# A 256-step recurrence with a feed-forward layer worked into it: the Hadamard transform moved from the down weights to the activations

**Profiler page.** How to read it: one execution, slowest core, us unless ns; L and a number is a source line. 1 busy time by engine, 2 the same in 40 slices (tenths; PEclk the granted TensorE clock), 3 DMA queues, 4 the chain that set the end, 5 groups by cost and what they waited for, 6 DMA issues and landing times. The chain is left out here.

```text
span 1286.2 us, 83068 instructions; the slowest of 8 cores (1258.7 to 1286.2 us)
## 1 busy us (share of the span) xinstructions
PE 1220.1 (95%) x30947; PEld 1052.8 (82%) x30947; DVE 1195.7 (93%) x12548; ACT 584.8 (45%) x4663; POOL 500.0 (39%) x2362
## 2 busy tenths in 40 slices
PE   8989999999999998999999999999999997799898
PEld 5878888888888887899999999899999974466675
DVE  6989999999999999999999999999999985677797
ACT  4434444444444443444444444444444433576563
POOL 2434444444444444444444444444444451011100
PEclk9999999999999999999999999999999999555599
DMA  4120000000000002000000000000000001950000
GB/s 121 51 85 18 18 18 19 20 19 21 21 21 21 21 21 72 5 5 5 5 5 5 5 5 5 5 5 5 6 5 5 5 6 45 290 191 2 2 1 17
DMA packets 14951, 38.64 MB, mean 30 GB/s; under 512 B 3664, under 2 KB 10576, under 8 KB 13776
## 3 DMA queue, kind: packets, MB, share of 16 engines
q1 hardware_dynamic: 14544, 33.32, 8.6%
HBM read 30.70 MB, written 2.62 MB: 26 GB/s over the span
## 5 line engine op out<-in xcount | busy, mean ns | idle before, releaser
L203 PE MATMUL osc_state<-osc_Tl,osc_CW 128*128 128x48 f16 x16384 | 615.7, 184 | 30.1 <-issue 5.8
L203 PEld LDWEIGHTS osc_state<-osc_Tl,osc_CW 128*128 128x128 f16 x16384 | 505.8, 96 | 119.9 <-DVE osc_Tl L554 100.6
L364 ACT ACTIVATE osc_T<-osc_state 128x2 f32<-128x2 f32 x2046 | 328.9, 172 | 581.8 <-PE osc_state L208 581.8
L236 PE MATMUL osc_main<-osc_Th,osc_CW 128*128 128x64 f16 x8192 | 377.4, 193 | 3.8 <-DVE osc_CW L441 3.8
L208 PE MATMUL osc_state<-osc_phi,osc_ID 128*128 128x2 f16 x2048 | 330.8, 171 | 3.2 <-DVE osc_phi L563 1.7
L367 ACT ACTIVATE osc_square<-osc_state 128x2 f32<-128x2 f32 x2046 | 323.7, 167 | 0.0
L554 DVE TENSOR_TENSOR osc_Tl<-osc_T,osc_Th 128x2 f16<-128x2 f32 x2048 | 316.4, 159 | 7.6 <-ACT osc_T L364 7.2
L236 PEld LDWEIGHTS osc_main<-osc_Th,osc_CW 128*128 128x128 f16 x8192 | 312.3, 97 | 4.9 <-DVE osc_CW L441 4.3
L559 DVE SCALAR_TENSOR_TENSOR osc_cube<-osc_square,osc_state 128x2 f32<-128x2 f32 x1536 | 224.4, 148 | 0.0
L208 PEld LDWEIGHTS osc_state<-osc_phi,osc_ID 128*128 128x128 f16 x2048 | 196.2, 96 | 7.5 <-DVE osc_phi L563 3.2
L567 DVE SCALAR_TENSOR_TENSOR osc_R<-osc_state,osc_R 128x4 f32<-128x4 f32 x1536 | 186.0, 152 | 0.0
(11 more groups left out here) (181 smaller groups left out, 2097.7 us busy)
## 6 DMA issues: line engine op xcount, KB each, us to landing
stage<-w_up SPq DMA_DIRECT2D x16, 512.0 KB, 3.9
RU<-moe_up SPq DMA_DIRECT2D x4, 2048.0 KB, 23.2
RD<-moe_down SPq DMA_DIRECT2D x1, 4096.0 KB, 41.9
RD<-w_down SPq DMA_DIRECT2D x1, 3072.0 KB, 16.4
qk<-qkv_qkp SPq DMA_DIRECT2D x16, 128.0 KB, 2.4
RD<-coup SPq DMA_DIRECT2D x1, 1024.0 KB, 7.0
RD<-w_down SPq DMA_DIRECT2D x1, 1024.0 KB, 11.2
wst<-w_qkv SPq DMA_DIRECT2D x1, 768.0 KB, 8.5
```

What stands on the lines that cost most here:

```text
L203: return pe.matmul(state[:, 2 * par + m // 2, o:o + WARM], CW[:, 0, k, m * P:(m + 1) * P], Tl[:, par, k:k + 1].to_broadcast([P, WARM]), st ...
L236: ins = pe.matmul(main_ps[:, m * LANE:m * LANE + 64], CW[:, wp, k, m * P:(m + 1) * P], Th[:, t % 2, k:k + 1].to_broadcast([P, 64]), start= ...
L364: act.activation(T[:, 1 + t % 2 if s == 0 else 0, half[h]], source(h), ACT.Tanh, scale=unit).then_inc(tanh_ready, 1)
```

**Starting point.**

| | before |
|---|---|
| median of 3 runs | 1288.44 us (1288.11 to 1289.21) |
| the profiled execution | 1287.98 us; span of its slowest core 1286.2 us |
| spans of the 8 cores | 1258.7 to 1286.2 us |
| mean granted TensorE clock of the cores | 0.947 to 0.984 |
| TensorE matmul, busy | 1220.1 us (95%) |
| VectorE, busy | 1195.7 us (93%) |
| ScalarE, busy | 584.8 us (45%) |
| GpSimd, busy | 500.0 us (39%) |

**Computes.**

```python
def _derivative(q, p, drive, coupling, bias):
    dq = q - q ** 3 / 3.0 - p + drive + jnp.tanh(q) @ coupling.T + bias
    dp = EPSILON * (q + ALPHA - BETA * p)
    return (dq, dp)
# four evaluations of it (Runge-Kutta) make one step; 256 steps, each from the one before

def _L0_ffn_ref(x, W1, W2, W3):
    up_gate = jnp.einsum('bsd,hd->bsh', x, W1)
    up_lin = jnp.einsum('bsd,hd->bsh', x, W3)
    hidden = jax.nn.silu(up_gate) * up_lin
    hidden = fwht(hidden)          # Hadamard transform over the 2048 units, 1/sqrt(2048)
    return jnp.einsum('bsh,dh->bsd', hidden, W2)

x = x + _L0_ffn_ref(_L0_cond_ref(cond, cond, x, ...), W1, W2, W3)
x = x + _L1_ffn_ref(_L1_cond_ref(x, cond, ...), ...)   # attention, then experts
```

**Change tried.**

- The four-level butterfly over the 16 chunks is made on the hidden activations (`level_early`, `level_late`, `last_level`), for 128 tokens, then 64, in the recurrence, and for the last 64 in `ffn`. The 256 instructions on the down weights go; the down weights are loaded in 16 pieces of 256 KB and split right after loading.
- Attention's weights, router and mask are loaded earlier and prepared by ScalarE and VectorE inside the recurrence; GpSimd's `prepare` goes from `ffn`.
- VectorE has no bulk piece in stage 0 any more: `spare` is called in stages 1 and 2 alone.
- The matmuls on zeros inside the recurrence go (those before it stay), the main product's tiles are 48 columns wide instead of 64, and its 32 tiles are spread 4, 14, 14 over the stages instead of 6, 14, 12.
- In `ffn` all 16 chunks are projected first, then transformed and multiplied in four batches.

```diff
-WARM = 48
+TILE = 48
-MAIN = (0, 6, 20, 32)
+MAIN = (0, 4, 18, 32)
...
-                    ins = pe.matmul(main_ps[:, m * LANE:m * LANE + 64], CW[:, wp, k, m * P:(m + 1) * P],
-                                    Th[:, t % 2, k:k + 1].to_broadcast([P, 64]), start=(n == 0),
+                    ins = pe.matmul(main_ps[:, m * LANE:m * LANE + TILE], CW[:, wp, k, m * P:(m + 1) * P],
+                                    Th[:, t % 2, k:k + 1].to_broadcast([P, TILE]), start=(n == 0),
...
             def fill_first(t):
-                n, at = gate_at(t)
-                c, phase = divmod(t - DOWN_FIRST, GATE_EVERY)
-                if 0 <= c < HC and phase == 0:
-                    down_early(c, 0, 2)
-                elif n is not None and n < HC and at:
-                    project_early(n, 8 * at - 4, 8 * at)
-                elif n is not None and n >= HC and at == 1:
-                    project_early(n, 8, 16)
-                else:
-                    warm_up(256, t)
+                n, at = gate_job(t)
+                if n is not None:
+                    project(n, 8 * at, 8 * at + 4)
+                j, first, last = down_at(t, 0)
+                if j is not None:
+                    down_early(j, first, last)
+                n, at = late_job(t, 0)
+                if n is not None:
+                    project(n, 8 * at, 8 * at + 8)
...
             def fill_last(t):
-                else:
-                    warm_up(384, t)
-                    warm_up(256, t)
...
-            def butterfly():
-                cols = RD[:, :, group * COLS:(group + 1) * COLS]
-                src = cols if lev == 0 else level[:, (lev + 1) % 2]
-                dst = cols if lev == LEVELS - 1 else level[:, lev % 2]
-                dve.tensor_tensor(dst.rearrange("p (i x) n -> p i x n", x=2)[:, :, minus], src[:, 0:HC // 2], src[:, HC // 2:HC],
+            def level_early(lev, a, minus):
+                if lev == 0:
+                    dve.wait_ge(hf_ready, a + 2)
+                else:
+                    dve.wait_ge(level_own, own.level)
+                src, dst, far = HF[lev % 2], HF[1 - lev % 2], 1 << lev
+                dve.tensor_tensor(dst[:, a + far * minus], src[:, a], src[:, a + far],
                                   ALU.subtract if minus else ALU.add).then_inc(level_own, 1)
...
             def spare(t, s):
-                if s == 0 and early_end and at_end == 0:
-                    hidden(n_end)
-                elif s < 2 and t >= 4 and own.level < BUTTERFLY * GROUPS:
-                    butterfly()
+                n, (j, at) = gated_job(t), mix_at(t)
+                if s == 1 and 0 <= t - DOWN_FIRST < HC * PARTS:
+                    split_down_low(*piece(t, DOWN_FIRST, HC * PARTS))
+                elif s == 1 and 0 <= t - PREP_FIRST < 25:
+                    prepare_low(t - PREP_FIRST)
+                elif s == 2 and 0 <= t - UP_FIRST < 2 * HC * PARTS:
+                    split_up_low(*piece(t, UP_FIRST, 2 * HC * PARTS))
+                elif n is not None and s == 1:
+                    gate(n)
+                elif n is not None:
+                    hidden(n)
...
                 seed(0, cubic[:], part[:])
-                spare(t, 0)
...
 def ffn
-            for i in range(HC + 4):
-                if i < HC:
-                    project(i)
-                if 2 <= i < HC + 2:
-                    transform(i - 2)
-                if i >= 4:
-                    down(i - 4)
+            for i in range(HC):
+                project(i)
+            transform(0)
+            transform(1)
+            for b in range(4):
+                down(b)
+                if b < 2:
+                    transform(b + 2)
...
-        @block.gpsimd
-        def _(pool):
-            prepare(pool)
...
             def prefetch(eng):
-                first = FIRST_GROUPS * COLS
-                eng.dma_start(RD[:, :, 0:first], d["w_down"][:, :, 0:first]).then_inc(l0_down, 16)
+                def load_down(c):
+                    if c >= 2:
+                        eng.wait_ge(wd_lo, PARTS * (c - 1))
+                    eng.dma_start(stage_down[:, c % 2], d["w_down"][:, c]).then_inc(l0_down[c % 2], 16)
...
                 for hc in range(2, HC):
                     eng.wait_ge(wu_lo, 8 * (hc - 1))
                     load_up(hc)
-                    if hc == 2:
-                        eng.dma_start(RD[:, :, first:D], d["w_down"][:, :, first:D]).then_inc(l0_down, 16)
+                    for c in (2 * hc - 1, 2 * hc):
+                        if c < HC:
+                            load_down(c)
+                    if hc == 8:
+                        eng.dma_start(wst[:], d["w_qkv"]).then_inc(in_att, 16)
...
```

More of the change, by code:

```diff
@@ new lines, with gate_job, late_job @@
+JOBS = HC + HC // 2
+LATE_FIRST = (194, 200, 207)
+LATE_DENSE = 214
+MIX_EARLY, MIX_LATE = 186, 234
+HAD_SCALE = 4 * H ** -0.5
+def gate_job(t):
+    n, at = divmod(t - GATE_FIRST, GATE_EVERY)
+    return (n, at) if 0 <= n < HC else (None, None)
+def late_job(t, stage):
+    if stage == 0:
+        for m, first in enumerate(LATE_FIRST):
+            if 0 <= t - first < 6:
+                return HC + m, t - first
+        m, at = divmod(t - LATE_DENSE - 1, 3)
+        at = 2 * at + 1
+    else:
+        m, at = divmod(t - LATE_DENSE, 3)
+        at = 2 * at
+    return (HC + 3 + m, at) if 0 <= m < 5 else (None, None)
@@ new lines, in gated_job, with mix_place, mix_at @@
+def gated_job(t):
+    n, at = divmod(t - GATE_FIRST, GATE_EVERY)
+    if at == 0 and 1 <= n <= HC:
+        return n - 1
+    n, at = late_job(t, 0)
+    return n if at == 5 else None
+def mix_place(t):
+    if t < MIX_EARLY or gated_job(t) is not None:
+        return -1
+    return t - MIX_EARLY - sum(t > first + 5 for first in LATE_FIRST)
+def mix_at(t):
+    if t >= MIX_LATE:
+        j, at = divmod(t - MIX_LATE, 3)
+        return (HC // 2 + j, at) if j < HC // 4 else (None, None)
+    j, at = divmod(mix_place(t), 3)
+    return (j, at) if 0 <= j < HC // 2 else (None, None)
@@ new lines, in down_at, with early_levels @@
+def down_at(t, stage):
+    j, at = divmod(mix_place(t), 3)
+    if stage == 0:
+        j, first, last = j - 1, (3, 8, 11)[at], (4, 9, 12)[at]
+    else:
+        j, first, last = (j - 1, j - 1, j)[at], (4, 9, 0)[at], (8, 11, 3)[at]
+    return (j, first, last) if 0 <= j < HC // 2 and t < MIX_LATE else (None, 0, 0)
+def early_levels():
+    at, free = {}, 0
+    for i in range(HC // 2):
+        free = max(free, 8 * i + 4)
+        ops = [(0, 2 * i, minus) for minus in range(2)]
+        if i % 2:
+            ops += [(1, 2 * i - 2 + a, minus) for a in range(2) for minus in range(2)]
+        if i % 4 == 3:
+            ops += [(2, 2 * i - 6 + a, minus) for a in range(4) for minus in range(2)]
+        for n, op in enumerate(ops):
+            at[free + n] = op
+        free += len(ops)
+    return at
@@ L95, in oscillator, with block_of @@
         DrS = sb("DrS", [P, 2, S, DC], F16)
-        coupS = RD[:, :, D - P:D]
-        Dr = RD[:, :, D - P - S * DC // HC:D - P].rearrange("p a (t k) -> p a t k", k=DC)
+        coupS = flat[:, 0:DC * D]
+        Dr = flat[:, DC * D:DC * D + S * DC].rearrange("p (t k) -> p t k", k=DC)
+        at = 0
+        def block_of(units):
+            nonlocal at
+            at += units * P
+            return flat[:, at - units * P:at].rearrange("p (u n) -> p u n", n=P)
+        HF = [block_of(HC), block_of(HC)]
+        HL = [block_of(HC // 2), block_of(HC // 2)]
         CW = sb("CW", [P, 2, DC, D], F16)
@@ L150, in bank_half, with piece, columns, job_bank @@
             return state[:, 2 * par + h, :].rearrange("p (m n) -> p m n", n=LANE)[:, 0:2, 0]
[L152 to L179, removed]
+        def piece(t, first, pieces):
+            n = t - first
+            return divmod(n, PARTS) if 0 <= n < pieces else (None, None)
+        def columns(quarter):
+            return slice(quarter * P, quarter * P + P)
+        def job_bank(n):
+            return had_ps if n < HC and n % 2 else gu_ps
+        def top(j, side):
+            return HF[0][:, j + side * HC // 2] if j < HC // 2 else HL[0][:, j - HC // 2 + side * HC // 4]
+        def mixed_pair(j, part):
+            if j < HC // 2:
+                return mix0[:, j:HC:HC // 2, part]
+            j -= HC // 2
+            return mixL[:].rearrange("p (x u c) h n -> p x u c h n", x=2, c=2)[:, :, j, :, part, 0:LATER - EARLY]
+        def mixed_unit(j, side, part):
+            if j < HC // 2:
+                return mix0[:, j + side * HC // 2, part]
+            u = 2 * (j - HC // 2) + side * HC // 2
+            return mixL[:, u:u + 2, part, 0:LATER - EARLY]
+        def in_halves(j, x):
+            return x if j < HC // 2 else x.rearrange("p (c n) -> p c n", c=2)
         half = [slice(0, 2), slice(2, 4)]
@@ L246, in couple_main, with kick, project @@
                     ins.then_inc(main_ready, 1)
[L248 to L255, removed]
+            def kick():
```

(217 more changed lines are left out.)

342 lines of the change are left out of this document (140 added, 202 removed).

**Outcome.** Run time went down by 1.6%.

| | before | after |
|---|---|---|
| median | 1288.28 us (4 runs, 1287.81 to 1289.21) | 1266.19 us (4 runs, 1265.89 to 1270.36) |
| spans of the 8 cores in the profile | 1258.7 to 1286.2 us | 1241.1 to 1268.6 us |
| recurrence, first to last write of `osc_M` (255 times), median of the cores | 1024.2 us | 1000.5 us |
| of it, the first 128 steps | 525.2 us | 505.5 us |
| of it, the rest | 499.0 us | 495.1 us |

The ratio is 0.9837, with a 95% interval of 0.9812 to 0.9863: the change saved 22.1 us. The profiled execution after took 1270.36 us, the longest of the four; its slowest core is core 3.

What follows compares the result with a forecast made beforehand. VectorE's stream of small instructions was taken to set the recurrence's pace over 256 strictly ordered steps. The terms summed as 1288 - 16.6 - 2 - 4 - 4 + 4 + 1, about 1266 us, range 1254 to 1280 us.

Steps and rivals of the forecast that it cites:

- The step: Recurrence: the 256 butterfly instructions, two a step from step 4, cost 128 steps 0.13 us each; removal gives -16.6 us.
- Sixteen later steps with a piece in stage 0: Recurrence: sixteen steps with the hidden product in stage 0 were to give another -2 us.
- longer runs of down products in stage 0: Recurrence, stage 0: longer runs of down products were to add about 1 us.
- Big loads that stop the recurrence: Recurrence: 256 KB pieces and earlier preparation of attention's weights win back perhaps half of some 8 us, -4 us.
- The feed-forward block: Feed-forward block: -4 us for GpSimd's preparation gone and +4 us for the butterfly over all units.
- GpSimd's work gone: Feed-forward block: GpSimd's preparation goes, and with it stretched VectorE instructions, -4 us.
- the butterfly across all units: Feed-forward block: it stands between last projection and first down product, so those products no longer overlap, +4 us.
- The clock as the way to the other side: Recurrence: without filler matmuls the clock could drop, costing some 77 us, about 1343 us; chance of slower 0.15.

**Why the time came out as predicted, and which step of the prediction missed.**

**The main cause.** The kernel is 22.1 us faster (1288.28 to 1266.19 us) mainly because VectorE no longer has a 128x128 piece in stage 0 of the recurrence's first 128 steps. With one such piece put back there, all other work the same, the kernel took 1281.69 us, 15.5 us more, and the steps 4.045 us; without it they take 3.916 us. The trace says why the place matters: stage 0 has VectorE's longest list, whose last instruction (the seed) starts 0.05 us behind the tanh that the next difference waits for. A piece of 0.28 us behind the seed moves that difference from 0.21 to 0.33 us behind the start of the tanh. In stages 1 and 2 the same piece begins ahead of the tanh and is over in time.

**The step, predicted 0.13 us on 128 steps, -16.6 us.** Right: 0.129 us, 16.5 us.

**Sixteen later steps with a piece in stage 0, predicted -2 us, and longer runs of down products in stage 0, +1 us.** The first is right: in the kernel before these sixteen steps were 0.11 to 0.15 us longer than their neighbours, 1.9 us together, and in the kernel after they are not. The second did not show: steps with down products were as long as those without. The steps from 128 on gave back 3.9 us in all (499.0 to 495.1 us in the median of the cores): these 1.9 us, 0.4 us by the last three of the 128 steps above, and 1.6 us that neither term names. These came from single steps 0.2 to 0.35 us longer than the rest, ten in the kernel before and six after; on the slowest core VectorE waits 0.2 to 0.3 us for nothing that the profile shows in all of these but one. Eight of the ten also went when the kernel before had only its big early load cut into pieces. Their cause stayed open.

**Big loads that stop the recurrence, predicted -4 us, half of some 8 us.** The size was about right: the stops took 6.6 us in the median of the cores before and 3.4 us after (8.9 and 2.9 us on the slowest). The mechanism was right for one of them. In the kernel before, the slowest core lost 5.8 us in steps 11 and 12, beside a 3 MB load, with the DMA engines 95% busy and TensorE waiting 3.41 us for nothing that the program shows. With that load cut into six pieces of 512 KB, and nothing else changed, this stop went and the kernel before took 1279.23 instead of 1287.79 us. But TensorE stopped beside smaller loads too. With only the big load cut, a second stop near 490 us grew from 1.9 to 3.7 us in the median of the cores, and the kernel after stops near 260 and 470 us, for up to 3.6 us on a core, beside loads of at most 768 KB. One such wait in the kernel after, core 4:

```profile
262.08 0.20 PE L288 MATMUL osc_state<-osc_Tl,osc_CW 128*128 128x48 f16 x1 [2.43 <-issue]
```

What TensorE waited for stays argued, as no run changed that alone. The DMA records of the traces speak for its own instructions: all 49 such waits longer than 0.85 us, in the recurrences of the six kernels profiled here, ended 1.2 to 1.6 us after the end of a 16 KB packet on the queue that the page lists as "q8 instruction", while such packets come some 4.7 us apart where nothing stops. The Trainium skill's page "Runtime: NRT & Kernel Launch", section "Instruction fetch mechanics", says that each engine's sequencer fetches its program in 16 KiB blocks over a DMA queue of its own, and calls the cost mostly hidden. The trace agrees on the blocks; if the fetch was the cause, its cost beside the 3 MB load was not hidden but 3.41 us.

**The feed-forward block, predicted 0 us (-4 for GpSimd's work gone, +4 for the butterfly across all units).** This step failed: the block went from 27.3 to 34.0 us, +6.7 us. The second term was too small. It counted the down products that no longer overlap with projections, and left out that the butterfly itself, some 28 VectorE instructions, stands in TensorE's way: with three of four levels left out the block took 29.0 us, so they cost 5.0 us. Where the clock was high, 2.7 us of it lay between the projections and 1.7 us ahead of the first transform; the remaining 0.6 us was not separated from changes of the clock. The clock is the other part that the term left out: in the block's first 3.3 us it was 0.52 on the slowest core, and behind the 3.7 us gap twelve down products took 4.16 instead of 2.75 us; all down products took 12.3 to 13.3 us on the cores, and 11.0 us on three cores of the run without the levels, where the clock was 1.00 throughout them. The first term was probably too large: in the kernel before, TensorE's waits for VectorE in this block add up to 3.2 us, less than the 4 us that were to come back. What GpSimd's absence gave by itself was not tried.

**The clock as the way to the other side, 77 us.** It did not happen: but for short stretches behind the stops, the recurrence runs at the high level (2.4 GHz) without the matmuls on zeros. With these put back and the main tiles 64 columns wide again the kernel took 1268.94 us, the same within its interval, with steps of 3.92 us. Within that interval they neither cost nor gave time there. The 77 us were also priced too high. The 0.46 us that the price of 1.8 us a step was worked out from is the time of sixteen weight loads, and a step that ran mostly at the low level (mean granted clock 0.54, behind a stop, the big load cut) took 5.25 instead of 4.04 us, 1.2 us more. The Trainium skill's page "TensorE: Matmul & The Clock Gate", section "What's actually happening", says that the clock depends on how busy TensorE has been and has two levels. By that alone, fewer columns a step may have cost the high level, and the trace shows that they did not.

**The sum.** That the predicted 1266 us and the measured 1266.19 us agree within a microsecond is in part luck, as the terms do not agree so well. In the profiled executions the slowest core's recurrence gave 25.9 us where 21.6 were predicted, the feed-forward block took 6.6 us where 0 was predicted, and the attention and expert blocks, at half clock for four of the page's slices in both (not six, as said ahead of the prediction), 1.1 us more. With 0.6 us more ahead of the recurrence that makes 17.6 us between these two executions, not 22.1: the one after, at 1270.36 us, was the longest of its four.

**What to carry to other kernels.**

In a chain of short dependent stages, what a piece of filling work costs is set by its place: put it where the engine that it occupies would wait anyway, and leave free the stage whose own list ends just as its next input arrives; here 0.28 us of work cost 0.13 us a step in one stage, and steps with such pieces in two other stages were as short as steps without (3.92 us). Moving a transform from weights to activations takes it off the preparation but puts it between two products: count its instructions in the waits of the engine behind it, not in their busy time. And when a program of tens of thousands of instructions runs beside its loads, cut a load of megabytes into pieces: six of 512 KB, one at a time, brought no stop of that kind. TensorE still stopped beside loads of up to 768 KB that started together, so spacing these out may be worth a try; no run here did it.

**What the runs showed of the hardware.**

- A 3 MB load beside the recurrence stopped TensorE for 3.41 us on a wait that no semaphore explains; six loads of 512 KB in its place did not. Beside loads of up to 768 KB that started within a few us of each other it still stopped, for up to 3.14 us.
- In the DMA records of all six kernels, each of the 49 such waits longer than 0.85 us ended 1.2 to 1.6 us after the end of a 16 KB packet on the instruction queue q8.
- The granted clock was 1.00 from 230 to 430 us of the recurrence with the matmuls on zeros gone and TensorE busy for 176 of 200 us instead of 192. It did fall behind the stops (0.60 from 475 to 480 us on core 4), and right behind the recurrence: the last step has no main product, the engine then idled for 0.95 us, and on seven of the eight cores the first 3.3 us of the projections ran at 0.50 to 0.57. Windows of core 3, the kernel after:

```profile
230.00:430.00 200.00, 176.46 (x5510) 163.47 (x5509) 199.39 (x2386) 93.80 (x894) 95.03 (x460) 1.00 0.10 29
...
1026.70:1030.00 3.30, 3.28 (x65) 3.30 (x66) 1.57 (x5) 0.45 (x2) 0.00 (x0) 0.52 0.02 5
```
